# Image attention rebuilt: scores per pair of heads over 32 channels, in four row sets

**Profile.** How to read it: one execution, slowest core, us unless ns; L and a number is a source line. 1 busy time by engine, 2 the same in 40 slices (tenths; PEclk the granted TensorE clock), 3 DMA queues, 4 the chain that set the end, 5 groups by cost and what they waited for, 6 DMA issues and landing times. The chain is left out here.

```text
span 5083.8 us, 96509 instructions
## 1 busy us (share of the span) xinstructions
PE 3586.0 (71%) x28153; PEld 3128.4 (62%) x28153; DVE 3171.6 (62%) x8113; ACT 1797.5 (35%) x5556; POOL 1881.2 (37%) x1421
## 2 busy tenths in 40 slices
PE   8699999973059917999999999993052216556555
PEld 8688888873059905888888888883041205444444
DVE  3688888876444476666666666665755799811111
ACT  0233333331024415656666666662020006511111
POOL 0112111212756602444444444442200005478887
PEclk9899999997579957999999999997585556678787
DMA  9300000001112242000000000006643000033333
GB/s 300 139 0 0 0 0 0 0 1 50 53 62 71 68 117 61 21 24 20 24 20 21 23 20 24 20 24 130 164 130 42 0 0 0 3 64 57 60 60 45
DMA packets 351225, 243.76 MB, mean 48 GB/s; under 512 B 74784, under 2 KB 326304, under 8 KB 349760
## 3 DMA queue, kind: packets, MB, share of 16 engines
q1 hardware_dynamic: 256208, 171.14, 12.1%
q0 software_dynamic: 50752, 46.50, 4.6%
q10 hardware_dynamic: 44208, 25.43, 2.0%
HBM read 130.72 MB, written 112.17 MB: 48 GB/s over the span
## 5 line engine op out<-in xcount | busy, mean ns | idle before, releaser
L1416 ACT ACTIVATE at_vb<-at_bank 32x128 f32<-32x128 f32 x2048 | 543.4, 265 | 39.2 <-PE at_bank L1334 0.6
L1342 PE MATMUL at_bank<-at_vb,at_pt 128*80 128x256 f32 x2048 | 528.0, 380 | 0.0
L1508 DVE TENSOR_TENSOR at_om<-at_bank,at_cols 80x256 f32<-80x256 f32 x1024 | 402.7, 413 | 100.1 <-PE at_bank L1342 97.1
L1267 POOL TENSOR_TENSOR at_pr<-at_pr,at_inv 80x640 f32<-80x640 f32 x128 | 162.4, 1269 | 795.3 <-DVE at_inv L1498 795.3
L1516 DVE TENSOR_REDUCE at_ot<-at_bank 128x80 f32<-128x320 f32 x512 | 250.0, 488 | 294.0 <-PE at_bank L1350 294.0
L394 PE MATMUL at_bank<-at_k,at_qm 128*128 128x128 f32 x2592 | 323.8, 278 | 75.7 <-DVE at_qm L527 75.7
L2244 DVE TENSOR_TENSOR ffn_y<-ffn_yps,ffn_x 108x384 f32<-108x384 f32 x64 | 35.7, 558 | 528.0 <-DMA out_dram<-ffn_y,ffn_at 511.6
L394 PEld LDWEIGHTS at_bank<-at_k,at_qm 128*128 128x128 f32 x2592 | 301.8, 192 | 94.8 <-DVE at_qm L527 63.2
L1316 PEld LDWEIGHTS at_bank<-at_kx,at_qm 128*80 128x80 f32 x4096 | 335.1, 153 | 39.5 <-POOL at_qm L1260 6.3
L2176 PE MATMUL ffn_up<-ffn_xt,ffn_wu 128*128 128x324 f32 (+1 forms) x384 | 192.1, 661 | 233.4 <-DVE ffn_xt L2234 187.1
L1316 PE MATMUL at_bank<-at_kx,at_qm 128*80 128x80 f32 (+1 forms) x4096 | 334.4, 235 | 5.4 <-POOL at_qm L1260 5.4
(11 more groups left out here) (284 smaller groups left out, 9400.3 us busy)
## 6 DMA issues: line engine op xcount, KB each, us to landing
tok_x<-in_patches_dram SPq DMA_DIRECT2D x98, 384.0 KB, 3.8
window_rows<-at_y SPq DMA_DIRECT2D x64, 448.0 KB, 3.1
sorted_rows<-wide_turned_rows SPq DMA_DIRECT2D x11, 1056.0 KB, 14.3
ffn_x<-sorted_rows SPq DMA_DIRECT2D x88, 132.0 KB, 2.1
add_y<-token_out SPq DMA_DIRECT2D x18, 576.0 KB, 4.3
h_keep<-front_h SPq DMA_DIRECT2D x6, 1728.0 KB, 15.1
out_dram<-back_h ACTq DMA_DIRECT2D x6, 1728.0 KB, 15.9
expert_rows<-lg_xn SPq DMA_DIRECT2D x54, 192.0 KB, 2.1
```

The costliest lines, as they stand in the source:

```text
L1342: pe.matmul(AV[0:Q8, t, :, :], pt[n % 2][:, t, :, :, :], vb[n % 2][:, t, :, :], start=True, stop=True).then_inc(av_ps, 1)
L1416: act.activation(vb[n % 2][rows, :, w, :], V[rows, :].rearrange("p (t k) -> p t k", t=2), ACT.Copy).then_inc(vb_in, 1)
L1508: dve.tensor_tensor(om[0:Q8, :, VC * t:VC * (t + 1)].rearrange("p w (g d) -> p w g d", g=HH), AV[0:Q8, t, :, :].rearrange("p w (g d) -> p ...
```

**Old kernel.**

| what | us |
|---|---|
| time before, median of 3 runs (5082.49 to 5088.77) | 5083.54 |
| the profiled execution, span | 5083.8 |
| TensorE busy, whole span | 3586.0 (71%) |
| VectorE busy, whole span | 3171.6 (62%) |
| ScalarE busy, whole span | 1797.5 (35%) |
| GpSimd busy, whole span | 1881.2 (37%) |

**Reference program.**

```python
def _L0_attn_ref(query, Wq, bq, Wk, bk, Wv, bv, Wo, bo):
    t_len, bsz, e = query.shape                      # 64 images, 324 positions, 128 channels; H = 8, HD = 16
    q = (query @ Wq.T + bq) * HD ** (-0.5)
    k = query @ Wk.T + bk
    v = query @ Wv.T + bv
    split = lambda x: x.reshape(t_len, bsz * H, HD).transpose(1, 0, 2)
    q, k, v = (split(q), split(k), split(v))
    ...
    q = q * cos + _rotate_half(q) * sin
    k = k * cos + _rotate_half(k) * sin
    w = jax.nn.softmax(jnp.einsum('bqd,bkd->bqk', q, k), axis=-1)
    attn = jnp.einsum('bqk,bkd->bqd', w, v).transpose(1, 0, 2).reshape(t_len, bsz, e)
    return attn @ Wo.T + bo
...
h = h + _L0_attn_ref(_layernorm(h, axis=-1), ...)
```

**Modification.** Each score matmul now takes the 32 channels of one pair of heads, on the 32 rows where they lie, for one position; sixteen of them make a step, and they go position by position, the four pairs in turn. A pair's four positions lie in one bank, so the maximum, the subtraction, the exponential, the turning of the probabilities and the attending work on two halves of two pairs each. The queries are copied twice instead of eight times, by one instruction on GpSimd. The bias of the keys is added on ScalarE and their turn is made on GpSimd; VectorE still turns the queries. The values have 66 columns with their sums instead of 128. The order of the work on TensorE, ScalarE and VectorE is new. Declarations of semaphores, `weigh`, the loads and the drain are left out of the diff here.

```diff
-        qm = s.sb("qm", [P, NP, NH, B])
-        vb = s.sb("vb", [P, NP, 2, P])
-        mx = s.sb("mx", [P, NP, 4])
-        pr = s.sb("pr", [P, NP, 4, B])
-        pt = s.sb("pt", [P, NP, 2, P])
-        rc = s.sb("rc", [P, NP, 2, 2])
...
+        qm = s.sb("qm", [P, NP, 2, B])
+        vb = s.sb("vb", [P, NP, 2, 2 * W33])
+        mx = s.sb("mx", [P, PAIRS, NP])
+        pr = s.sb("pr", [P, 2, NP, 2, B])
+        pt = s.sb("pt", [P, 2, NP, P])
+        rc = s.sb("rc", [P, 2, NP, 2])
...
-        S = [bank[:, n, :].rearrange("p (i t) -> p i t", t=P) for n in range(NP)]
-        PT = bank[:, 0:2, :].rearrange("p a (b c d) -> p a b c d", b=2, c=2)
-        AV = bank[:, 2:4, :].rearrange("p a (b c d) -> p a b c d", b=2, c=2)
-        Q, QR, K, KR = bank[:, 4, 0:N], bank[:, 4, N:2 * N], bank[:, 5, 0:N], bank[:, 5, N:2 * N]
+        S = bank[:, 0:PAIRS, 0:N].rearrange("p r (n b) -> p r n b", b=B)
+        PT = bank[:, 4, :].rearrange("p (n b) -> p n b", n=NP)
+        OT = bank[:, 4, :].rearrange("p (n b) -> p n b", n=NP)
+        AV = bank[:, 5, 0:NP * 2 * W33].rearrange("p (n k d) -> p n k d", n=NP, k=2)
+        Y = bank[:, 5, 0:N]
+        Q, QR = bank[:, 6, 0:N], bank[:, 6, N:2 * N]
         V = bank[:, 6, :].rearrange("p (n e) -> p n e", n=NP)
-        XT = bank[:, 4, 0:N]
-        OT, Y = bank[:, 7, :].rearrange("p (n b) -> p n b", n=NP), bank[:, 7, 0:N]
+        K, KR = bank[:, 7, 0:N], bank[:, 7, N:2 * N]
+        XT = bank[:, 7, 0:N]
...
 
             def front(g):
                 pool.wait_ge(normed, 2 * (g + 1))
                 pool.tensor_tensor(h[:, bass.ds(g * N, N)], h[:, bass.ds(g * N, N)], bo[:, :], ALU.add)\
                     .then_inc(bias_added, 1)
-                wait_for(pool, masked, NH * g)
-                pool.wait_ge(roped, 4 * g + 2)
-                pool.tensor_tensor(q[:, :], q1[:, :], q2[:, :], ALU.add).then_inc(qk_in, 1)
-                wait_for(pool, scored, NP * g)
-                pool.wait_ge(roped, 4 * g + 4)
-                pool.tensor_tensor(k[:, :], k1[:, :], k2[:, :], ALU.add).then_inc(qk_in, 1)
+                for n, t in enumerate((k1, k2)):
+                    pool.wait_ge(k_biased, 2 * g + n + 1)
+                    pool.tensor_tensor(by_nb(t), by_nb(t), turns[:, 2 + n:3 + n, :].broadcast_to([P, NP, B]), ALU.mult)\
+                        .then_inc(k_turned, 1)
+                wait_for(pool, scored, 2 * g)
+                pool.wait_ge(k_turned, 2 * (g + 1))
+                pool.tensor_tensor(k[:, :], k1[:, :], k2[:, :], ALU.add).then_inc(k_in, 1)
+                wait_for(pool, masked, g)
+                pool.wait_ge(q_turned, 2 * (g + 1))
+                pool.tensor_tensor(q[:, :], q1[:, :], q2[:, :], ALU.add).then_inc(q_in, 1)
+                pool.wait_ge(q_in, g + 1)
+                pool.tensor_tensor(qm[:, :, :, :], by_nb(q).unsqueeze(2).broadcast_to([P, NP, 2, B]), pairs, ALU.mult)\
+                    .then_inc(masked, 1)
 
...
+            def project_k(g):
                 pe.wait_ge(xt_in, g + 1)
-                wait_for(pe, roped, 4 * g)
-                for ps, wt in ((Q, wq), (QR, wqr), (K, wk), (KR, wkr)):
-                    pe.matmul(ps, wt[:, :], xt[:, :, 0, :], start=True, stop=True).then_inc(qk_ps, 1)
+                pe.matmul(K, wk[:, :], xt[:, :, 0, :], start=True, stop=True).then_inc(k_ps, 1)
+                pe.matmul(KR, wkr[:, :], xt[:, :, 0, :], start=True, stop=True).then_inc(k_ps, 1)
+
+            def project_q(g):
+                wait_for(pe, v_in, 2 * g)
+                pe.matmul(Q, wq[:, :], xt[:, :, 0, :], start=True, stop=True).then_inc(q_ps, 1)
+                pe.matmul(QR, wqr[:, :], xt[:, :, 0, :], start=True, stop=True).then_inc(q_ps, 1)
 
             def project_v(g):
 
-                wait_for(pe, v_in, 2 * g)
+                pe.wait_ge(q_turned, 2 * (g + 1))
                 for n in range(NP):
                     last = pe.matmul(V[:, n, :], xt[:, n, :, :], wv[:, :], start=True, stop=True)
                 last.then_inc(v_ps, 1)
 
-            def score(g, positions):
-                pe.wait_ge(masked, NH * (g + 1))
-                pe.wait_ge(qk_in, 2 * (g + 1))
-                for n in positions:
-                    if n == 2:
-                        wait_for(pe, on_in, 2 * g)
-                    for i in range(4):
-                        last = pe.matmul(S[n][:, i, :], qm[:, n, 2 * i:2 * i + 2, :],
-                                         k[:, (n // 2) * P:(n // 2) * P + P], start=True, stop=True)
-                    last.then_inc(scored, 1)
+            def score(g):
+
+                pe.wait_ge(k_in, g + 1)
+                pe.wait_ge(masked, g + 1)
+                wait_for(pe, shifted, 2 * g)
+                for n in range(NP):
+                    for r in range(PAIRS):
+                        own = slice(2 * HD * r, 2 * HD * (r + 1))
+                        last = pe.matmul(S[:, r, n, :], qm[own, n, :, :], k[own, n * B:(n + 1) * B],
+                                         start=True, stop=True)
+                        if n == NP - 1 and r % 2:
+                            last.then_inc(scored, 1)
 
...
-            def turn_probabilities(g):
-                pe.wait_ge(raised, NP * (g + 1))
-                pe.wait_ge(shifted, NP * (g + 1))
+            def turn_probabilities(g, half):
+                pe.wait_ge(raised, 2 * g + half + 1)
+                if half:
+                    pe.wait_ge(pt_in, 2 * g + 1)
+                else:
+                    wait_for(pe, ot_in, g)
                 for n in range(NP):
-                    for i in range(2):
-                        last = pe.transpose(PT[:, n // 2, n % 2, i, :], pr[:, n, 2 * i:2 * i + 2, :],
-                                            c["ident"][:, :])
-                    if n % 2:
-                        last.then_inc(pt_ps, 1)
-
-            def attend(g):
-                pe.wait_ge(v_in, 2 * (g + 1))
+                    last = pe.transpose(PT[:, n, :], pr[:, half, n, :, :], c["ident"][:, :])
+                last.then_inc(pt_ps, 1)
+
+            def attend(g, half):
+                pe.wait_ge(pt_in, 2 * g + half + 1)
+                if half:
+                    pe.wait_ge(on_in, 4 * g + 2)
+                else:
+                    pe.wait_ge(v_in, 2 * (g + 1))
+                    wait_for(pe, h_in, g)
                 for n in range(NP):
-                    if n % 2 == 0:
-                        pe.wait_ge(pt_in, 2 * g + n // 2 + 1)
-                    for i in range(2):
-                        last = pe.matmul(AV[:, n // 2, n % 2, i, :], pt[:, n, i, :], vb[:, n, i, :],
-                                         start=True, stop=True)
+                    last = pe.matmul(AV[:, n, :, :], pt[:, half, n, :], vb[:, n, half, :], start=True, stop=True)
                 last.then_inc(av_ps, 1)
...
             def one(g, before, after, later):
+                score(g)
                 if after:
-                    turn_rows_(g + 1)
-                score(g, (0, 1))
+                    project_k(g + 1)
                 if before:
                     turn_heads(g - 1)
-                score(g, (2, 3))
                 if after:
-                    project(g + 1)
+                    project_q(g + 1)
                 if before:
                     project_out(g - 1)
-                turn_probabilities(g)
+                turn_probabilities(g, 0)
                 if after:
                     project_v(g + 1)
-                attend(g)
+                attend(g, 0)
+                turn_probabilities(g, 1)
+                if later:
+                    turn_rows_(g + 2)
+                attend(g, 1)
 
             turn_rows_(0)
-            project(0)
+            project_k(0)
+            project_q(0)
             project_v(0)
+            turn_rows_(1)
             run(pe, one)
             turn_heads(G - 1)
             project_out(G - 1)
...
+            def bias_keys(g):
+                wait_for(act, k_in, g)
+                for n, (ps, to) in enumerate(((K, k1), (KR, k2))):
+                    act.wait_ge(k_ps, 2 * (g + 1))
+                    act.activation(to[:, :], ps, ACT.Identity, bias=cols[:, 2 + n:3 + n]).then_inc(k_biased, 1)
...
             def one(g, before, after, later):
+                raise_scores(g, 0)
                 if after:
-                    front(g + 1)
-                for n in range(NP):
-                    if n == 2 and before:
-                        keep_even(g - 1)
-                    act.wait_ge(shifted, NP * g + n + 1)
-                    act.activation(pr[:, n, :, :], pr[:, n, :, :], ACT.Exp).then_inc(raised, 1)
-                wait_for(act, av_ps, g)
-                for n in range(2):
-                    act.wait_ge(pt_ps, 2 * g + n + 1)
-                    act.activation(pt[:, 2 * n:2 * n + 2, :, :], PT[:, n, :, :, :], ACT.Copy).then_inc(pt_in, 1)
+                    bias_keys(g + 1)
+                if before:
+                    keep_even(g - 1)
```

(176 more changed lines are left out.)

**Forecast.** TensorE and VectorE were both taken as full; afterwards a serial chain binds: 1.7 us of scores plus 8.8 to 9.1 gives 10.6 to 10.8 against 11.37, saving 45 to 60 us over 81 pairs: 5033 us, range 4960 to 5125.

**Outcome.** Change in run time: -1.6%.

The changed kernel takes 5005.47 us (4995.71 to 5006.78, 4 runs) against 5083.91 us, 78.4 us less: a ratio of 0.984, 95% interval 0.9826 to 0.9854. Its profiled execution spans 5003.3 us.

A forecast was written before the change was run, and what follows sets the result against it.

The forecast's parts named there:

- no engine had slack: Image attention, 300 to 1000 us: TensorE busy 92%, VectorE 89%; TensorE waits about 1 us per pair for eight masking products.
- VectorE falls from 10.1 to about 7 us: Image attention, per pair: masking, two key rotations and half the maxima's and subtractions' fixed cost leave VectorE, no longer a bound.
- The scores, taken as 1.7 us: TensorE's 32 score instructions per pair shrink from 4.0 us to an estimated 1.2 to 2.1, four row sets in turn.
- A chain of 8.8 to 9.1 us behind the scores: Serial work after the scores: sum of parities at 3.8 us, first attend 6.9, second about 9; period 10.6 to 10.8.
- the mask on GpSimd hides: The queries' mask, now one GpSimd product, is ready about 6.8 us after the scores' end and adds no time.
- The way to be slower: Loading 128 weight columns keeps score instructions 0.12 us apart: scores 4 us, period about 12.9, near 5210 us; slower overall 0.27.
- The prediction's reading of 0.122 us: Spacing of the old score instructions on TensorE, two groups of 16 about 0.122 us apart, 4.0 us a pair.
- The prediction's saving of 45 to 60 us: Image attention over 81 pairs: period falls from 11.37 to 10.6 to 10.8 us, saving 45 to 60 us.

**Why the prediction was right, and where its sizes were off.**

The time came out at 5005 us, where 5033 was predicted and 4960 to 5125 was the range. The main cause: the step of the image attention fell from 11.32 to 10.30 us, because VectorE no longer makes the eight masked copies of the queries for which the scores waited, and because the new scores, which stand in a serial step, take 1.12 us instead of 4.0 by overlapping when neighbours use the four sets of rows in turn. Each half of this was tried by itself. In the kernel before, with only two of eight masks made, the time fell to 4979 us: the release of VectorE by itself is worth 105 us there, with the scores as long as they were. The masks were not put back on VectorE in the new layout, and the turns of the keys, which also left VectorE, were not tried alone; in the new layout it shows only that TensorE's wait for the masks is gone. In the changed kernel, with the score matmuls ordered so that neighbours mostly use the same rows, the time rose to 5175 us, 91 us above the kernel before: without the full overlap the new layout loses. That neighbours on the same rows also write the same bank was not separated.

*That no engine had slack, and TensorE waited 1 us for the masks.* Half right. TensorE's wait is gone, and with the masks cut it was busy without a gap at 10.12 us a step. But TensorE had much more slack than was said: with three quarters of the old score matmuls left out, the old kernel still took 5056 us, 28 us less, since the scores went on waiting for the masks.

*That VectorE falls from 10.1 to about 7 us and is no bound.* Right that it is no bound: TensorE no longer waits for the masks, and the path runs through the even rows. The size was short: VectorE is busy 8.1 us a step (78.6% of 10.30). The subtraction of the mean, which the change does not touch, takes 1.80 us a step for its two instructions where it took 0.59, and those 1.2 us are about the difference; the cause is dealt with at the end. The sum itself is not complete: the masks and the two key turns taken from 10.1 us leave 6.1, and what the prediction added to come to 7 it does not name.

*The scores, taken as 1.7 us from an estimate of 1.2 to 2.1.* The mechanism was right and the size too large: 1.12 us, below the whole estimate, for which the prediction gives no working. This accounts for more than the 28 us between 5033 and 5005: 0.6 us over 81 steps is 47 us. In the same layout the scores took 1.61 us with two sets in turn and 2.60 with one, at full clock, so four sets in turn make them 2.3 times shorter than one. The Trainium skill, "TensorE: Matmul & The Clock Gate", section "Measured speedup vs the span model", gives 3.07 times for four such sets with 512 moving columns; this kernel's matmuls have 64, and the measured 2.3 holds for them.

*A chain of 8.8 to 9.1 us behind the scores.* Right in kind, a little short: 9.18 us, and 9.19 with two row sets or one, so that step = scores + 9.2 held when the order of the scores was changed alone. Its stations came where they were placed: the sum of parities was done 3.9 us after the scores (3.8 was said), the first attending 7.0 (6.9). Against the middle of the estimate the whole is 0.2 us a step too long, some 16 us, and with the 5 us of the rest of the program it took back what the shorter scores gave beyond those 28. The chain is the reason why scores 2.9 us shorter, and 0.9 us less of waiting for masks, brought only 1.02 us a step. TensorE now waits 1.56 us for the sum of parities and 0.54 us for the evacuated probabilities, and its busy time fell by 2.2 us a step (92% of 11.32 to 79.5% of 10.30), not by 2.9, since its other work became some 0.7 us longer. That the way through the even rows is the path was shown by moving that one ScalarE instruction ahead of the exponentials: 4952 us, a step of 9.68. So some 0.6 us a step lay in that one place in ScalarE's order. The old order, with only two of eight masks and a quarter of the score matmuls, had nearly the same step, 9.65 us (4944 us); it keeps other work on VectorE than the new layout does, so that the two agree is no proof of a common limit.

*That the mask on GpSimd hides.* Right: it ends 2.3 us before the next scores.

*The way to be slower, that row sets do not overlap: 4 us of scores, about 5210 us.* When the order took most of the overlap away, it came true in kind, at 5175 us. The scores then took 2.60 us at full clock rather than 4, which is 1.48 us more than with four sets in turn, or 120 us over 81 steps: enough by itself to be slower than the kernel before. The rest of the 170 us over the changed kernel came with the granted clock, which averaged 0.85 from 300 to 900 us there. The prediction's reading of 0.122 us between the old score instructions was a little high; their starts stand 0.112 us apart.

The prediction's saving of 45 to 60 us was too small against 78, then, by the scores, less what the chain was longer. That 5005 lies as near to 5033 as it does is in part luck: an error of 47 us in the scores stood against 16 in the chain and 5 in the rest.

**What to carry to other kernels.**

Ask which of two nearly full engines the other waits for: a small wait at the head of the fuller one (0.9 us of 11.3) told that the masks on VectorE, more than the scores on TensorE, set the step: 1.6 us less of masks gained 1.20 us a step, 2.7 us less of scores 0.35. Small matmuls on 32 rows paid here when neighbours in the program used different row sets (5005 us against 5175), so put that order into the loop. When a rewrite makes a step serial, look in the new trace for the instruction that merely stands in the wrong place of its engine's order; here one of them was worth as much as two thirds of the change.

**What the runs showed of the hardware that was not expected.**

The granted clock does not follow the busy share. The changed kernel kept 1.00 from 300 to 1000 us with TensorE busy 79.5%, and the kernel before with two of eight masks kept 1.00 with TensorE busy all the time. With the matmuls of the changed kernel on one row set at a time the clock averaged 0.85 from 300 to 900 us, and with two sets in turn 0.96. With one set TensorE was busy 92% of that stretch, but part of this is the low clock itself, at which the instructions take longer; in a step at full clock it was busy 9.67 of 11.78 us (82%), a share between the two that kept the clock. The clock fell to 0.50 at the end of a group of scores of 2.75 us, ordered one set of 32 rows after the other, and in that step was back some 3 us later. In other steps it fell in the middle of the scores and stayed down longer. What in that stretch brought it down was not tried further.

Matmuls on different row sets start almost together. In the changed kernel the 32 score instructions start in groups of four within 0.02 us, one group every 0.11 us; 0.11 us is also the distance of the old score instructions on all 128 rows, and of those on the same 32 rows. So four row sets in turn start four instructions in the time of one. That the whole group is only 2.3 times shorter than with one set at a time has two reasons: the last instruction takes its 0.27 us in either order, and with one set at a time the starts still come 0.05 to 0.06 us apart in the middle of the group, as if one pair overlapped the next there. That the pairs also write different banks was not kept apart.

A VectorE instruction can be held up by GpSimd. The subtraction of the mean, from SBUF to SBUF, took 338 ns before (from 300 to 1000 us) and 953 ns on average after, where it now falls beside the new GpSimd products:

```profile
...
L511 DVE TENSOR_SCALAR at_xn<-front_h,all_mean,all_rstd 128x128 f32 x124 | 36.8, 338 | 0.0
...
```

In the kernel after, the one that starts at 598.91 us takes 1.20 us and ends at 600.11, just after the mask of GpSimd (598.98 to 600.02). The masks of VectorE in the kernel before keep the two cases apart. Each step makes eight equal ones; of the 496 between 300 and 1000 us, the 124 that overlap an instruction of GpSimd, the first two of each step, take 700 to 819 ns, and the other 372 take 336 to 343. That is also why leaving out the last six took only 1.57 us of 3.01 from VectorE. The Trainium skill, "SBUF — State Buffer", section "SBUF: two separate sides", says that VectorE and GpSimd share a pair of ports, which one instruction holds to its end; the ends in these traces agree with that. It cost the changed kernel nothing that shows: VectorE's next work, the first half's weights, waited for TensorE until about the same time.
